# Strassen's seven products for the gate and up projections of layer 0, in place of eight

**Profile.** How to read it: one execution, slowest core, us unless ns; L and a number is a source line. 1 busy time by engine, 2 the same in 40 slices (tenths; PEclk the granted TensorE clock), 3 DMA queues, 4 the chain that set the end, 5 groups by cost and what they waited for, 6 DMA issues and landing times.

```text
span 1166.5 us, 14597 instructions; the slowest of 8 cores (1165.9 to 1166.5 us)
## 1 busy us (share of the span) xinstructions
PE 1147.6 (98%) x5382; PEld 525.3 (45%) x5382; DVE 507.3 (43%) x606; ACT 287.4 (25%) x365; POOL 171.9 (15%) x321
## 2 busy tenths in 40 slices
PE   5999999999999999999999999999999999999998
PEld 3444444444444444444444444444444444444444
DVE  4233331556666664125556884011234333343343
ACT  4211111122123111112222723523113133322310
POOL 4222211110111111111011122221000000011121
PEclk9999999999999999999999999999999999999999
DMA  9997888666665775546653599994010122566786
GB/s 212 215 148 97 95 134 174 108 105 110 115 100 72 165 131 78 78 82 106 112 99 58 88 137 149 157 146 115 0 19 19 37 37 48 88 113 103 150 175 174
DMA packets 91398, 126.88 MB, mean 109 GB/s; under 512 B 48192, under 2 KB 48448, under 8 KB 91328
## 3 DMA queue, kind: packets, MB, share of 16 engines
q0 software_dynamic: 35200, 77.61, 46.6%
q1 hardware_dynamic: 56128, 48.33, 17.0%
HBM read 159.47 MB, written 20.97 MB: 155 GB/s over the span
## 4 chain that ended last, share of the span: by engine, by line
PE 97%; DMA 1%; issue 0%; DVE 0%; ACT 0%; POOL 0%; SPq 0%; DVEq 0%; ACTq 0%; POOLq 0%
PE PS L238 97%; DMA S<-xtok 1%; PE PS L249 0%; ACT S L472 0%; SPq L1031 0%; ACT S L478 0%; DVE S L634 0%; POOL MV L911 0%; POOL MV L903 0%; DVE S L822 0%; DVE BN L623 0%; DVE BN L624 0%; DVE S L847 0%; DVE S L850 0%; SPq L1070 0%
## 5 line engine op out<-in xcount | busy, mean ns | idle before, releaser
L238 PE MATMUL PS<-S 128*128 128x512 bf16 x5264 | 1134.9, 379 | 2.1 <-DVE S L822 1.7
L238 PEld LDWEIGHTS PS<-S 128*128 128x128 bf16 x5264 | 514.7, 98 | 620.2 <-issue 5.0
L769 DVE TENSOR_TENSOR S<-S,PS 128x512 bf16<-128x512 bf16 x96 | 65.5, 686 | 186.6 <-PE PS L238 182.6
L514 ACT ACTIVATE S<-PS 128x512 bf16<-128x512 f32 x96 | 57.2, 598 | 259.1 <-PE PS L238 256.2
L593 ACT ACTIVATE S<-PS,CB 128x2048 bf16<-128x2048 f32 x16 | 31.5, 1968 | 183.9 <-DVE CB L836 183.9
L834 DVE TENSOR_REDUCE CB<-PS 128x1 f32<-128x1024 f32 x32 | 39.2, 1225 | 71.6 <-PE PS L238 71.6
L997 POOL DMA_DIRECT2D S<-x1s x32 | 17.3, 539 | 338.6 <-DVE S L850 314.6
L915 POOL DMA_DIRECT2D S<-wg x48 | 28.4, 592 | 233.6 <-PE PS L238 233.2
L533 ACT ACTIVATE S<-PS 128x512 bf16<-128x512 f32 x32 | 19.1, 597 | 172.9 <-PE PS L238 172.9
L814 DVE SCALAR_TENSOR_TENSOR S<-S,PS 128x1024 f32<-128x1024 f32 x16 | 19.5, 1220 | 84.0 <-PE PS L238 84.0
L847 DVE TENSOR_TENSOR S<-PS,S 128x512 f32<-128x512 f32 (+1 forms) x33 | 22.3, 675 | 69.2 <-PE PS L238 69.2
(11 more groups left out here) (73 smaller groups left out, 464.1 us busy)
## 6 DMA issues: line engine op xcount, KB each, us to landing
S<-wg POOLq DMA_DIRECT2D x48, 256.0 KB, 5.6
S<-wu POOLq DMA_DIRECT2D x48, 256.0 KB, 6.4
S<-wd POOLq DMA_DIRECT2D x16, 768.0 KB, 7.8
S<-xtok SPq DMA_DIRECT2D x16, 512.0 KB, 9.5
S<-xt SPq DMA_DIRECT2D x16, 512.0 KB, 14.1
x1s<-S SPq DMA_DIRECT2D x16, 512.0 KB, 3.8
S<-x1s POOLq DMA_DIRECT2D x32, 256.0 KB, 7.1
out<-S SPq DMA_DIRECT2D x31, 256.0 KB, 6.6
```

The source lines that it names most:

```text
L238: ins = te.matmul(dst, l, r, start=(i == 0), stop=(i == n - 1))
L514: se.activation(sil(n), ps(bank("gate", h, m, s)), AF.Silu, scale=1.0 / 127.0).then_inc(silu.h, silu.tick((h, m, s)))
L769: ve.tensor_mul(hb(m, s), sil(n), ps(bank("up", h, m, s))).then_inc(hid.h, hid.tick((h, m, s)))
```

**Old kernel.**

| | us |
|---|---|
| median of 3 runs (lowest, highest) | 1167.31 (1167.01, 1169.21) |
| the profiled execution, its own time | 1167.57 |
| its span, slowest core (8 cores: 1165.9 to 1166.5) | 1166.5 |
| PE busy | 1147.6 (98%) |
| VectorE (DVE) busy | 507.3 (43%) |
| ScalarE (ACT) busy | 287.4 (25%) |
| POOL busy | 171.9 (15%) |
| share of PE in the chain that ended last | 97% |

**Computes.**

```python
xn = _layernorm(x)
z = sigmoid(xn @ Wz.T + bz); h_tilde = xn @ Wh.T + bh
s = scan(log(1 - z + 1e-8), z * h_tilde)        # h_t = (1 - z_t) h_(t-1) + z_t h_tilde_t
gate = einsum('bsd,hd->bsh', xn, w_gate / 127)  # 3072 hidden
up = einsum('bsd,hd->bsh', xn, w_up / 127)
g = silu(einsum('bsh,dh->bsd', silu(gate) * up, w_down / 127))
x = x + s * g
...                                             # layer 1
```

**Change tried.** Two hidden tiles (m = 2p and 2p + 1), the two halves of the 1024 inputs and the two spans of a half form 2x2 blocks. A step p computes both tiles and both spans of gate and of up with 7 products of 4 matmuls for each of the two, 56 matmuls where there were 64. The sums of weight blocks (S2, S3, S4, and S1 in place of A21) are made by VectorE during the step before; those of activations (T1 to T4) once per half. Sums of products are made partly by PSUM accumulation, on a bank that ScalarE seeds with a copy, partly on VectorE. The first four tiles of half 0 stay direct; so there are 10 steps in half 0 and 12 in half 1. The T blocks lie where the token mixing of half 0 writes, so `mix(0, ...)` moves from the gate stage of h = 1 to its down stage; the other work placed between steps is spread by `late`. The weight ring has 10 slots instead of 8 for the gate and up tiles.

```diff
+DIRECT = [(m, 0) for m in range(4)] + [(m, 1) for m in range(4)]
+STEPS = [list(range(2, 12)), list(range(12))]
+
+
...
+        def product(h, p, wt, i):
+
+
+            key = (h, p, wt)
+            m = 2 * p
+            if i == 1:
+                pe.wait_ge(w_in[w_index(w_base(h, 0) + 4 * p + wt)], w_base(h, 0) + 4 * p + wt)
+                b = take("wa", *key)
+                freed[b] = (hid if wt else silu, (h, m, 0))
+            elif i == 7:
+                pe.wait_ge(t_v, (h, T3))
+                pe.wait_ge(s_v, (*key, S4))
+                b = take("we", *key)
+                freed[b] = (hid if wt else silu, (h, m + 1, 0))
+                nb = ring[0]
+                ring.rotate(-1)
+                bank_of["wb", key] = nb
+                bank_of["wb_after", key] = (freed[nb][0].name, freed[nb][1])
+                freed[nb] = (hid if wt else silu, (h, m, 1))
+            else:
+                b = bank_of[{2: "wa", 4: "we"}.get(i, "wb"), key]
+                if i in (2, 6):
+                    pe.wait_ge(seed_act, key)
+                elif i == 4:
+                    pe.wait_ge(m7_act, key)
+                    pe.wait_ge(t_v, (h, T4))
+                elif i == 5:
+                    pe.wait_ge(w_act, key)
+                else:
+                    pe.wait_ge(c22_v, key)
+            blk = {1: A11, 2: A12, 3: S4, 4: A22, 5: A21, 6: S2, 7: S3}[i]
+            col = a_col(h, p, wt, blk)
+            for c in range(4):
+                if i in (1, 2, 3):
+                    rhs = xn_span(h, c + (4 if i > 1 else 0), 1 if i == 3 else 0)
+                else:
+                    rhs = bf(t_col({4: T4, 5: T1, 6: T2, 7: T3}[i]) + c * 512, 512)
+                ins = te.matmul(ps(b), S[:, col + c * 128:col + (c + 1) * 128], rhs, start=c == 0 and i in (1, 7),
+                                stop=c == 3 or i not in (1, 7), skip_group_check=i not in (1, 7))
+            ins.then_inc(wino_mm.h, wino_mm.tick((*key, i)))
+
...
+                for p in STEPS[h]:
+                    product(h, p, 0, 1)
+                    product(h, p, 0, 7)
+                    if p > STEPS[h][0]:
+                        product(h, p - 1, 1, 3)
+                    for wt, i in ((1, 1), (1, 7), (0, 2), (0, 6), (1, 2), (1, 6), (0, 4), (0, 5), (1, 4), (1, 5), (0, 3)):
+                        product(h, p, wt, i)
+                    if h == 1 and p in (2, 3):
+                        sums(0, (p - 2,))
+                product(h, 11, 1, 3)
...
+        def seed(h, p, wt):
+
+            key = (h, p, wt)
+            ac.wait_ge(wino_mm, (*key, 1))
+            if ("wb_after", key) in bank_of:
+                name, of = bank_of["wb_after", key]
+                ac.wait_ge(named[name], of)
+            se.activation(ps(bank("wb", *key)), ps(bank("wa", *key)), AF.Identity).then_inc(seed_act.h, seed_act.tick(key))
+
+        def m7_copy(h, p, wt):
+            key = (h, p, wt)
+            ac.wait_ge(wino_mm, (*key, 7))
+            if p > STEPS[h][0]:
+                if wt:
+                    ac.wait_ge(hid, (h, 2 * p - 1, 1))
+                else:
+                    ac.wait_ge(silu, (h, 2 * p - 1, 1))
+            se.activation(m7_buf(wt), ps(bank("we", *key)), AF.Identity).then_inc(m7_act.h, m7_act.tick(key))
+
+        def w_copy(h, p, wt):
+            key = (h, p, wt)
+            ac.wait_ge(wino_mm, (*key, 6))
+            if p > STEPS[h][0]:
+                ac.wait_ge(c21_v, (h, p - 1, wt))
+            se.activation(w_buf(wt), ps(bank("wb", *key)), AF.Identity).then_inc(w_act.h, w_act.tick(key))
+
...
+                for p in STEPS[h]:
+                    key = (h, p, 0)
+                    seed(h, p, 0)
+                    m7_copy(h, p, 0)
+                    seed(h, p, 1)
+                    m7_copy(h, p, 1)
+                    if (h, p) == (1, 0):
                         square(0, 7)
-                    if h == 1 and (m, s) == (3, 1):
+                    ac.wait_ge(wino_mm, (*key, 2))
+                    step_silu(h, p, 0, ps(bank("wa", *key)))
+                    w_copy(h, p, 0)
+                    w_copy(h, p, 1)
+                    ac.wait_ge(c21_v, key)
+                    step_silu(h, p, 2, ps(bank("we", *key)))
+                    ac.wait_ge(c22_v, key)
+                    step_silu(h, p, 3, m7_buf(0))
+                    ac.wait_ge(wino_mm, (*key, 3))
+                    step_silu(h, p, 1, ps(bank("wb", *key)))
+                    if (h, p) == (1, 4):
                         rstd(0)
...
+        def s_blocks(h, p, wt):
+
+            a = [bf(a_col(h, p, wt, i), 512) for i in range(7)]
+            k = w_base(h, 0) + 4 * p + wt
+            dv.wait_ge(w_in[w_index(k)], k)
+            dv.wait_ge(w_in[w_index(k + 2)], k + 2)
+            if p - 2 >= STEPS[h][0]:
+                dv.wait_ge(wino_mm, (h, p - 2, wt, 3))
+            elif h:
+                dv.wait_ge(down_mm, (0, 6 + p, 1))
+            ve.tensor_sub(a[S3], a[A11], a[A21]).then_inc(s_v.h, s_v.tick((h, p, wt, S3)))
+            ve.tensor_add(a[A21], a[A21], a[A22]).then_inc(s_v.h, s_v.tick((h, p, wt, A21)))
+            dv.wait_ge(s_v, (h, p, wt, A21))
+            ve.tensor_sub(a[S2], a[A21], a[A11]).then_inc(s_v.h, s_v.tick((h, p, wt, S2)))
+            dv.wait_ge(s_v, (h, p, wt, S2))
+            ve.tensor_sub(a[S4], a[A12], a[S2]).then_inc(s_v.h, s_v.tick((h, p, wt, S4)))
+
+        def t_blocks(h, part):
+
+            b = chunks(bf(XN + h * 8192, 8192), 8)
+            b11, b12, b21, b22 = [b[:, 4 * i:4 * i + 4, 512 * j:512 * j + 512] for i in range(2) for j in range(2)]
+            t = [chunks(bf(t_col(i), 2048), 4) for i in range(4)]
+            if part == 0:
+                if h:
+                    dv.wait_ge(down_mm, (0, 0, 0))
+                    for i in range(12, NT):
+                        dv.wait_ge(xn_tr[i % 4], i)
+                else:
+                    dv.wait_ge(a_copy, 6)
+                    dv.wait_ge(v_copy, 7)
+                ve.tensor_sub(t[T1], b12, b11).then_inc(t_v.h, t_v.tick((h, T1)))
+                ve.tensor_sub(t[T3], b22, b12).then_inc(t_v.h, t_v.tick((h, T3)))
+            else:
+                dv.wait_ge(t_v, (h, T1))
+                ve.tensor_sub(t[T2], b22, t[T1]).then_inc(t_v.h, t_v.tick((h, T2)))
+                dv.wait_ge(t_v, (h, T2))
+                ve.tensor_sub(t[T4], b21, t[T2]).then_inc(t_v.h, t_v.tick((h, T4)))
+
+        def c21(h, p, wt):
+            key = (h, p, wt)
+            e = ps(bank("we", *key))
+            dv.wait_ge(wino_mm, (*key, 4))
+            dv.wait_ge(w_act, key)
+            ve.tensor_add(e, e, w_buf(wt)).then_inc(c21_v.h, c21_v.tick(key))
+
+        def c22(h, p, wt):
+            key = (h, p, wt)
+            dv.wait_ge(wino_mm, (*key, 5))
+            dv.wait_ge(m7_act, key)
+            ve.tensor_add(m7_buf(wt), ps(bank("wb", *key)), m7_buf(wt)).then_inc(c22_v.h, c22_v.tick(key))
+
...
+        def late(h, p):
+
+            if h == 0:
+                if p > 2 and p < 11:
+                    norm(p + 5)
+                if p < 10:
+                    stats(p + 6)
+            elif p < 2:
+                norm_sums(0, 7, p)
+            elif p in (3, 4):
+                mean_var(0, (p - 3,))
+                if p == 4:
+                    affine(0, 0, 0, (0,))
+            elif p > 4:
+                i = p - 4
+                affine(0, i // 4, i // 2 % 2, (i % 2,))
+
         def layer0():
             for h in range(2):
-                for n, (m, s) in enumerate(gate_order(h)):
-                    first = h == 0 and n < 4
-                    if first and n == 3:
+                for n, (m, s) in enumerate(DIRECT if h == 0 else []):
+                    if n == 3:
                         copy(7)
                     dv.wait_ge(up_mm, (h, m, s))
                     dv.wait_ge(silu, (h, m, s))
                     ve.tensor_mul(hb(m, s), sil(n), ps(bank("up", h, m, s))).then_inc(hid.h, hid.tick((h, m, s)))
-                    if first and n == 0:
+                    if n == 0:
                         stats(6)
-                    elif first and n == 1:
+                    elif n == 1:
                         stats(7)
-                    elif first and n == 2:
+                    elif n == 2:
                         norm(7)
-                    if h == 0 and n == 7:
-                        dv.wait_ge(cb_in, 0)
-                        ve.tensor_scalar(CB[:, NBZ:NBZ + 8], CB[:, 0:8], 0.5, None, ALU.mult).then_inc(nbz.h, nbz.tick(0))
-                    if h == 0 and s == 1 and 4 <= m < 20:
-                        i = 8 + (m - 4) // 2
-                        if m % 2 == 0:
-                            stats(i)
-                        else:
-                            norm(i)
-                    if h == 1 and s == 1:
-                        if m == 1:
-                            norm_sums(0, 7)
-                        elif m == 3:
-                            mean_var(0)
```

(187 more changed lines are left out.)

65 lines of the change are left out of this document (39 added, 26 removed).

**Effect.**

| us | before | after |
|---|---|---|
| median | 1167.74 (4 runs) | 1177.88 (4 runs, 1177.76 to 1179.71) |
| span, slowest core | 1166.5 | 1176.7 (8 cores: 1169.8 to 1176.7) |
| PE busy | 1147.6 | 1113.5 |
| DVE busy | 507.3 | 635.7 |
| ACT busy | 287.4 | 365.4 |

The account below looks back on a forecast made before the run. TensorE was taken to bound the layer 0 stages. 37.9 us saved, 10 + 13.3 + 6 + 3 = 32.3 given back, net 5.6 faster, less 1 to 2 for weight loads: 1163 us, range 1151 to 1177.

Parts of the forecast that it names:

- The step that failed: Whole kernel: weight loads now have less lead, for which 1 to 2 us come off the net gain of 5.6 us.
- The saving: Layer 0: 22 steps drop 8 matmuls each, 176 in all at 0.2155 us, worth 37.9 us.
- The start of layer 1: Before layer 1: two of eight mix steps stand behind the last scan, 13.3 us of idle TensorE.
- The change of halves: Step 0 of half 1: S blocks behind the last scan delay product 7 some 8 us, crowding adds 2: 10 us.
- The steps: Steps with LayerNorm sums, mean and variance, and rstd on ScalarE lose about 6 us together; VectorE's loop otherwise just fits.
- The named way to the other side: VectorE's loop 0.6 us longer than estimated: some 16 steps lengthen, near 10 us, and the kernel takes about 1173 us.
- The clock: Restarting a cold TensorE twice costs 3 us.

Follow-up runs that it names:

- the fastest experiment: Changed kernel, transposes as plain copies, input loads held back, mixing two tiles earlier, S blocks before the scan, last LayerNorm sums and square a step later: 1143.2 us.

**Why the prediction was wrong.**

It said 1163 us, 5 us faster; the kernel took 1177.9, 10 us slower than before, outside the range of 1151 to 1177. The main cause is one wait that the prediction did not have: TensorE stood 12.3 us in front of the first down product of half 0, for weights that were still on their way, and lost another 2.3 us at half clock behind it. In a control kernel of 1177.0 us (the changed one, its 24 transposing transfers made plain copies), with the loads that were in flight beside these weights held back and nothing else changed, the time was 1164.1.

- **The step that failed** is "I take 1 to 2 us off that for weight loads that now have less lead". No load was named or priced for it. The down weights used to be issued 138 us ahead of their use; with the S blocks (sums of weight blocks) in their buffer they are issued 10 us ahead. Their median landing time over the whole kernel before was 7.8 us, and at that pace 10 would have done. But in those 10 us eight loads of 512 KB of the transposed input, released at 155 us by the last norm, are in flight on another queue, and the weights took 22 us. Held back until the weights had landed, the input loads left them 9.0 us, and the first down product waited for nothing; a wait of 0.9 us came up before the second output tile. The DMA share was at or near 1.0 from 172 to 190 us. The same burst ran in the kernel before, beside z and h weights: z tiles issued with it took 9.6 us there and 17.1 after, where the queue of the weights was fuller too (four pairs of z and h tiles and the down weights in 17 us, against three pairs in 14). So the burst was needed for the delay, as the run shows; what the fuller queue added was not measured. The Trainium skill, DMA: Bandwidth & Descriptors, section Queues, rings and completion order, has each DMA engine take turns between the queues it has work for, a packet at a time; that the weights were slowed by a burst on another queue agrees with it, though no run here shows the turns themselves.
- **The saving** of 176 matmuls was put at 37.9 us. Undisturbed steps of 56 matmuls repeat every 12.08 us, 0.216 us each, so it is 38.0 us: seeding a bank on ScalarE and adding onto it costs TensorE no pace. The Trainium skill, TensorE: Matmul & The Clock Gate, section Wait — 56ns, not 53.3ns?, gives 215.7 ns from start to start at 512 columns for the fast clock; the trace agrees.
- **The start of layer 1**, where two mix steps stand behind the last scan, was put at 13.3 us and took 13.7. Moving the mixing two tiles earlier alone gave 16.6 us, wait and slow clock together, and showed that VectorE had room for it.
- **The change of halves** was put at 10 us of waiting (8 for the S blocks, 2 for a crowded step 0). The wait was 8.0 us, and product 3 of step 0 did not wait at all, since TensorE itself came late. The 8 came from three operations of 0.43 us behind the scan; the kernel makes four there (A21 becomes S1 as well), so the size was right and the count was not. The cause was half right: making the S blocks before the scan gained about 1.5 us only. ScalarE's square for the second LayerNorm and VectorE's last sum of products in a step (c22) hang on the same scan, and with the S blocks out of the way product 5 waited 2.7 us and product 3 up to 3.9, by core. With the square and the sums moved behind step 0 as well, 3.4 us more came back.
- **The steps** were put at 6 us, for the LayerNorm sums, mean and variance, and the rstd. The waits inside the steps add up to 6.0 (c22 5.3, S blocks 0.7), but this agreement is in part luck: the steps named lost 2.9 us (0.9 with the sums, 2.0 with mean and variance), 1.6 us came from weight tiles that landed late for the S blocks, and the rest is pieces of 0.5 us or less. On the other cores c22 cost 3.2 to 4.7 us. The named way to the other side, a loop of VectorE 0.6 us longer in 16 steps, did not come: the nine repeats of half 0 take 12.09 to 12.53 us, five of them 12.16 or 12.17.
- **The clock** was put at 3 us for two restarts. The two waits it was meant for cost 2.7 and 2.5 us, the one before the first down product 2.3, and the 2.0 us wait with mean and variance 1.7. The estimate per restart, 1.5, was too small, and there were two more of them.

The sum after: 38.0 saved; 12.3 + 8.0 + 13.7 of long waits, 9.2 of slow clock, 6.0 in the steps, together 49.2 back. The start of the kernel waits 0.8 us longer, and one wait of 1.7 us that the kernel before had in layer 1 is gone: 10.3 us slower, where the spans of the slowest cores differ by 10.2.

That the control without the burst came out at 1164.1, near the 1163 forecast, is partly luck too. The clock was put 3.9 us too low, the change of halves 2.0 us too high, and that the wait of 1.7 us in layer 1 would go was not forecast; most of this cancels.

The seven products are a gain in themselves: in the control with the input loads held back, the mixing two tiles earlier, the S blocks ahead of the scan and the last LayerNorm sums and the square a step later, the same matmuls took 1143.2 us, 2.2% less than before. That kernel leaves out the transpositions, which by the control is worth 0.9 us.

**What to carry to other kernels.**

When a change takes over an idle buffer, ask which early load went into it, find the new issue time, and list everything else in flight between that time and its use, on all queues; a landing time from a quiet stretch is no price. Work that sits between stages as filler is free only where the next stage does not wait for it: moved behind the last scan, the same mix steps cost 13.7 us. Before taking one operation off a serial chain, look for the next thing that hangs on its end, on every engine that works in order.

**What the runs showed of the hardware.**

- The same 768 KB load, issued at the same time behind the same tiles of its queue, takes 9.0 us or 21.5 us, by whether 4 MB on another queue are in flight with it (22.1 us in the changed kernel).
- After waits of 8.0, 12.3 and 13.7 us TensorE runs 5.3, 4.6 and 5.0 us at 1.2 GHz: what a wait costs behind itself, 2.3 to 2.7 us, did not grow with its length in these three. Shorter waits cost from nothing to as much: behind a wait of 3.2 us, the same on all eight cores, 56 matmuls took 12.25 us on three cores and up to 15.2 us on the others, and a wait of 2.0 us was followed by the lower clock on five cores of eight.
- VectorE operations of 0.69 us that do not depend on each other start 0.60 us apart (400.91, 401.51 and 402.11 us in the changed kernel); four S block operations of 0.42 us, two of them dependent on the one before, take 1.73 us (334.86 to 336.59).
- Over 1140 us of nearly unbroken matmuls on all eight cores, the mean granted clock of a core was 0.996 to 1.0 in the profiled execution of the fastest experiment.
